# Experts 1 to 7 of a top-2 mixture computed on gathered blocks of 256 rows in place of all 1024 tokens

### What is the reference?

```python
# x after attention: 1024 tokens x 128; E = 8 experts, F = 512, TOP_K = 2
n = layer_norm(x, g1, be1)
x = res + n + (n @ mix_w + mix_b)
res = x
n = layer_norm(x, g2, be2)
flat = n.reshape(-1, D)
probs = jax.nn.softmax(flat @ router_w, axis=-1)
topw, topi = jax.lax.top_k(probs, TOP_K)
combine = jnp.sum(jax.nn.one_hot(topi, E, dtype=flat.dtype) * topw[..., None], axis=1)
h = jax.nn.silu(jnp.einsum('td,edf->tef', flat, w1) + b1)
y = jnp.einsum('tef,efd->ted', h, w2) + b2
out = jnp.einsum('te,ted->td', combine, y)
return res + out.reshape(B, S, D)
```

### What was edited?

Expert 0 stays dense. For experts 1 to 7 the tokens are put into lists. A mask of the two chosen experts goes through 9 small matmuls that give each token its rank in each expert's list. All 16 queue issues of GpSimd (8 token tiles, first and second choice) write rows of 132 floats (128 features, token number, first choice) to a zeroed DRAM buffer with room for 1024 rows for each expert. Then 14 blocks of 256 rows are read back: one for each of the 7 experts, and 7 whose expert and place are worked out on VectorE and read into SyncE's registers; their weights are copied inside SBUF. A block is transposed, goes through up, Silu and down in 256-column matmuls, is transposed back and scattered to a second DRAM buffer by token number. At the end that buffer is loaded and added with the two probabilities.

The block constants, and GpSimd's program after the norms (the wait for the lists' slots follows all eight weight splits):

```diff
+PAGE, PAGES, ROW = 256, 4, 132
+NDYN = (2 * TOK) // PAGE - 1
+NBLK = NX - ND + NDYN
+NIN, NOUT = 4, 3
...
+            for e in range(4, NX):
+                w_low(e)
+
+            pool.wait_ge(s["z_xs"], 16)
+            pool.wait_ge(s["v_slot"], 1)
...
+            for t in range(NT):
+                for kth in range(2):
+                    pool.indirect_dma_start(
+                        out=xs_dram, out_offset=bass.IndirectOffsetOnAxis(ap=slot_i[:, kth, t:t + 1], axis=0),
+                        in_=zrow[:, t, :], in_offset=None, bounds_check=SLOTS - 1, oob_is_err=False
+                    ).then_inc(s["sc_x"], 16)
+
+            pool.wait_ge(s["z_ys"], 16)
+            for b in range(NBLK):
+
+                pool.wait_ge(s["v_id"], b + 1)
+                pool.wait_ge(s["v_yrow"], b + 1)
+                for i in range(2):
+                    pool.indirect_dma_start(
+                        out=ys_dram, out_offset=bass.IndirectOffsetOnAxis(ap=id_i[:, b % NOUT, i:i + 1], axis=0),
+                        in_=yrow[:, b % NOUT, i], in_offset=None, bounds_check=2 * TOK - 1, oob_is_err=False
+                    ).then_inc(sc_y[b % NOUT], 16)
```

SyncE, up to the first block, and its weights for the last seven:

```diff
+            sp.wait_ge(s["t_pv"], NT)
+            sp.wait_ge(s["sc_x"], 2 * NT * 16)
+            load_block(0)
+            for b in range(NBLK):
+                if b + 1 < NBLK:
+                    load_block(b + 1)
...
+                if NX - ND + 2 <= b + 1 < NBLK:
+                    load_weights(b + 1, 0)
+                if b >= NX - ND + 2:
+                    load_weights(b, 1)
```

VectorE: the end of expert 0, the helpers of a block and their order:

```diff
+            for n in range(CH - 1):
+                h_low(n)
+            w_high(5)
+            h_low(CH - 1)
+            w_high(6)
+            w_high(7)
...
+            def block_in_low(b):
+
+                dve.wait_ge(s["a_n2b"], 2 * b + 2)
+                dve.tensor_tensor(n2b_lo[:, b % 2], n2b[:, b % 2], n2b_hi[:, b % 2].bitcast(F32), ALU.subtract
+                                  ).then_inc(s["v_n2b"], 1)
+
+            def block_ids(b):
+
+                dve.wait_ge(ld_in[b % NIN], 16 * (b // NIN + 1))
+                if b >= NOUT:
+                    dve.wait_ge(sc_y[b % NOUT], 32 * (b // NOUT))
+                mine = float(NX - ND - b) if b < NX - ND else dyn_rank[:, b - (NX - ND):b - (NX - ND) + 1]
+                k.then(dve.tensor_scalar(second[:, b % 2], xin[:, b % NIN, :, E + 1], mine, float(TOK),
+                                         ALU.not_equal, ALU.mult))
+                dve.scalar_tensor_tensor(out=id_i[:, b % NOUT], in0=xin[:, b % NIN, :, E], scalar=4096.0,
+                                         in1=second[:, b % 2], op0=ALU.add, op1=ALU.add).then_inc(s["v_id"], 1)
+
+            def block_low(b, pair):
+
+                n = 2 * b + pair
+                dve.wait_ge(s["a_h"], n + 1)
+                if b >= 2:
+                    dve.wait_ge(s["t_d"], b - 1)
+                hi, lo = pair_of(h_hi, n), pair_of(h_lo, n)
+                f = h_f[:, n % 2, 0:512]
+                dve.tensor_scalar(hi, f, 1.0, None, ALU.mult).then_inc(s["v_hh"], 1)
+                dve.wait_ge(s["v_hh"], n + 1)
+                dve.tensor_tensor(lo, f, hi.bitcast(F32), ALU.subtract).then_inc(s["v_h"], 1)
+
+            def block_rows(b):
+
+                dve.wait_ge(s["t_out"], b + 1)
+                if b >= NOUT:
+                    dve.wait_ge(sc_y[b % NOUT], 32 * (b // NOUT))
+                dve.tensor_copy(yrow[:, b % NOUT], ps[:, 5, 0:PAGE].rearrange("p (i d) -> p i d", d=E)
+                                ).then_inc(s["v_yrow"], 1)
+
+            block_in_low(0)
+            block_ids(0)
+            for b in range(NBLK):
+                block_low(b, 0)
+                if b == 0:
+                    add_dense(ND - 1, 0)
+                if b == 1:
+                    add_dense(ND - 1, 1)
+                if b >= 2:
+                    block_rows(b - 2)
+                if b + 1 < NBLK:
+                    block_in_low(b + 1)
+                    block_ids(b + 1)
+                block_low(b, 1)
+                if b == 1:
+                    dynamic_blocks()
+            block_rows(NBLK - 2)
+            block_rows(NBLK - 1)
```

TensorE's order of the blocks:

```diff
+                for c in (2 * pair, 2 * pair + 1):
+                    o = ps[:, n % 4, PAGE * (c % 2):PAGE * (c % 2) + PAGE]
+                    cols = slice(128 * c, 128 * c + 128)
+                    pe.matmul(o, lo[:, cols], n2b_hi[:, b % 2], start=True, stop=False)
+                    pe.matmul(o, hi[:, cols], n2b_hi[:, b % 2], start=False, stop=False)
+                    m = pe.matmul(o, hi[:, cols], n2b_lo[:, b % 2], start=False, stop=True)
...
+            block_in(0)
+            for b in range(NBLK):
+                block_up(b, 0)
+                if b + 1 < NBLK:
+                    block_in(b + 1)
+                if b == 0:
+                    dense_tokens(ND - 1, 0)
+                if b >= 1:
+                    block_down(b - 1, 0)
+                if b == 1:
+                    dense_tokens(ND - 1, 1)
+                if b >= 2:
+                    block_out(b - 2)
+                block_up(b, 1)
+                if b >= 1:
+                    block_down(b - 1, 1)
```

More of the change, by code:

```diff
@@ L136, in build @@
         m_full = sb("m_full", [128, S])
-        topx_hi = sb("topx_hi", [128, NH, S], F32R)
-        topx_lo = sb("topx_lo", [128, NH, S], F32R)
+        topx = sb("topx", [128, 2, NH * S], F32R)
+        topx_hi, topx_lo = (topx[:, i].rearrange("p (h s) -> p h s", s=S) for i in range(2))
         em = sb("em", [128, 4, 2, NH])
@@ new lines, in build @@
+        nth = sb("nth", [128, NDYN])
+        expert_no = sb("expert_no", [128, NX])
+        opened = sb("opened", [128, NX * 3])
+        place = sb("place", [128, NX * 3])
+        nones = sb("nones", [128, NX * 3])
+        spare = dec[:].rearrange("p a n -> p (a n)")
+        same, taken, at_row = (spare[:, 168 * i:168 * i + 168].rearrange("p (k c) -> p k c", k=NDYN) for i in range(3))
+        of_e = sb("of_e", [128, NDYN, NX])
+        of_n = sb("of_n", [128, NDYN, NX])
+        dyn_f = sb("dyn_f", [128, 2, NDYN])
@@ new lines, in build @@
+        dyn_i = sb("dyn_i", [128, 2, NDYN], mybir.dt.int32)
+        dyn_rank = sb("dyn_rank", [128, NDYN])
+        b1_of = spare[:, 504:728].rearrange("p (k c e) -> p k c e", k=NDYN, c=FC)
+        b1_dyn = sb("b1_dyn", [128, NDYN, FC])
+        b2_of = sb("b2_of", [128, NDYN, NX])
+        b2_dyn = sb("b2_dyn", [128, NDYN])
+        second = sb("second", [128, 2, 2])
+        id_i = sb("id_i", [128, NOUT, 2], mybir.dt.int32)
+        raw = sb("raw", [128, 2, 2 * F])
+        y2 = raw[:].rearrange("p k (t d) -> p k t d", d=E)
@@ L220, in build, with blocks_before, weights_of, pair_of @@
         ld_ctx = [s["ld_ctx0"], s["ld_ctx1"]]
+        ld_in = [s[f"ld_in{n}"] for n in range(NIN)]
+        ld_wd = [[s["ld_wu0"], s["ld_wu1"]], [s["ld_wn0"], s["ld_wn1"]]]
+        ld_y = [s["ld_y0"], s["ld_y1"]]
+        sc_y = [s[f"sc_y{n}"] for n in range(NOUT)]
+        def blocks_before(n, m, b):
+            return sum(c % m == n for c in range(b))
+        def weights_of(b):
+            if b < NX - ND:
+                return w_hi[:, ND + b], w_lo[:, ND + b]
+            k = b - (NX - ND)
+            return wd[:, k % 2, 0], wd[:, k % 2, 1]
+        def pair_of(h, n):
+            return h[:, n // 2 % HB, 512 * (n % 2):512 * (n % 2) + 512]
+        def first_bias(b, c):
+            if b < NX - ND:
+                return vecs_t[:, FC * (ND + b) + c:FC * (ND + b) + c + 1]
+            return b1_dyn[:, b - (NX - ND), c:c + 1]
+        def second_bias(b):
+            if b < NX - ND:
+                return vecs_t[:, B2_AT + ND + b:B2_AT + ND + b + 1]
+            return b2_dyn[:, b - (NX - ND):b - (NX - ND) + 1]
         def u_half():
@@ L275, in load_next @@
+            for e in range(2, NX):
                 sp.wait_ge(s["v_whi"], e - 1)
                 sp.wait_ge(s["p_wlo"], e - 1)
[L277 to L288, removed]
@@ L290, in _, with load_block @@
-            with sp.Fori(2, NX // 2) as i:
-                for slot in range(2):
-                    load_next(2 * i + slot, slot)
+                load_raw(sp, e, e % 2)
+            def load_block(b):
+                if b >= NIN:
+                    sp.wait_ge(s["t_in"], b - NIN + 1)
+                    sp.wait_ge(s["v_id"], b - NIN + 1)
+                if b < NX - ND:
+                    at = (ND + b) * PAGES * PAGE
+                    rows = xs_dram[at:at + PAGE, :]
+                else:
+                    k = b - (NX - ND)
+                    at = sp.value_load(dyn_i[0:1, 0, k:k + 1], min_val=0, max_val=SLOTS - PAGE)
+                    rows = xs_dram[bass.ds(at, PAGE), :]
+                sp.dma_start(xin[:, b % NIN], rows.rearrange("(i p) w -> p i w", p=128)).then_inc(ld_in[b % NIN], 16)
@@ new lines, in load_weights @@
+            def load_weights(b, part):
+                k = b - (NX - ND)
+                if k >= 2:
+                    if part:
```

(251 more changed lines are left out.)

414 lines of the change are left out of this document (165 added, 249 removed).

### What does the profiler show before the change?

The page is one execution under the profiler, slowest core; times in us unless marked ns, Lnnn a source line. Parts: engine busy times, 40 slices in busy tenths (PEclk is TensorE's granted clock), DMA queues, the critical chain, the costliest instruction groups (busy, mean ns, idle before and its releaser), DMA issues.

```text
span 168.3 us, 2550 instructions
## 1 busy us (share of the span) xinstructions
PE 151.6 (90%) x879; PEld 114.3 (68%) x879; DVE 120.6 (72%) x265; ACT 95.6 (57%) x131; POOL 35.3 (21%) x44
## 2 busy tenths in 40 slices
PE   0969689999999989969999989989999899999970
PEld 0359665777655857747888868868678688688760
DVE  1798394549599786893865895893984967958881
ACT  4062131224226577996586866858678676768700
POOL 7850000460306400000160410500500502300000
PEclk9995558999999999999999999999999999999998
DMA  4992000044000000000299640040040000000006
GB/s 136 220 239 74 0 6 0 0 129 125 4 0 2 2 0 0 4 0 0 39 440 432 222 125 0 0 125 0 0 125 0 0 0 0 4 0 0 0 2 125
DMA packets 11540, 10.84 MB, mean 64 GB/s; under 512 B 1749, under 2 KB 10242, under 8 KB 11274
## 3 DMA queue, kind: packets, MB, share of 16 engines
q1 hardware_dynamic: 10474, 10.19, 20.4%
q10 hardware_dynamic: 1056, 0.52, 1.2%
HBM read 10.15 MB, written 0.56 MB: 64 GB/s over the span
## 4 chain that ended last, share of the span: by engine, by line
PE 57%; DVE 21%; ACT 10%; issue 7%; DMA 3%; DVEq 1%; SPq 0%; ACTq 0%
DVE h_lo L858 10%; PE ps L1245 6%; PE ps L1247 5%; PE ps L1246 5%; PE ps L1075 4%; PE ps L997 4%; ACT h_hi L515 4%; PE ps L1020 4%; PE ps L1168 4%; PE ps L1169 4%; PE ps L1170 4%; DMA comb_all<-in_x 3%; DVE part_all L910 2%; PE ps L1058 2%; PE ps L1044 2%
## 5 line engine op out<-in xcount | busy, mean ns | idle before, releaser
L858 DVE TENSOR_TENSOR h_lo<-h_f,h_hi 128x1024 fp32r<-128x1024 f32 x30 | 43.3, 1447 | 14.0 <-ACT h_hi L515 14.0
L511 ACT ACTIVATE h_f<-ps,b_now 128x1024 f32<-128x1024 f32 x30 | 33.6, 1120 | 22.7 <-PE ps L1170 17.4
L361 POOL TENSOR_TENSOR w_lo<-raw,w_hi 128x1024 fp32r<-128x1024 f32 x8 | 20.2, 2526 | 92.2 <-DVE w_hi L683 92.2
L515 ACT ACTIVATE h_hi<-ps,b_now 128x1024 fp32r<-128x1024 f32 x30 | 33.3, 1110 | 0.0
L1245 PE MATMUL ps<-h_hi,w_hi 128*128 128x512 f32 x64 | 26.1, 408 | 2.0 <-DVE h_lo L858 2.0
L1168 PE MATMUL ps<-n_hi,w_hi 128*128 128x512 f32 x64 | 25.5, 398 | 1.4 <-ACT h_hi L515 1.4
L1247 PE MATMUL ps<-h_lo,w_hi 128*128 128x512 f32 x64 | 25.3, 396 | 0.0
L1169 PE MATMUL ps<-n_hi,w_lo 128*128 128x512 f32 x64 | 25.3, 395 | 0.0
L1246 PE MATMUL ps<-h_hi,w_lo 128*128 128x512 f32 x64 | 25.2, 394 | 0.0
L1170 PE MATMUL ps<-n_lo,w_hi 128*128 128x512 f32 x64 | 25.0, 390 | 0.0
L997 PE MATMUL ps<-ident_bf 128*128 128x512 bf16 x46 | 14.2, 446 | 3.8 <-ACT ident_bf L392 3.8
(11 more groups left out here) (185 smaller groups left out, 207.7 us busy)
## 6 DMA issues: line engine op xcount, KB each, us to landing
raw<-in_L_ffn_w SPq DMA_DIRECT2D x16, 256.0 KB, 3.1
comb_all<-comb_dram SPq DMA_DIRECT2D x1, 3072.0 KB, 11.5
comb_all<-comb_dram SPq DMA_DIRECT2D x1, 1024.0 KB, 4.4
comb_all<-in_ctx ACTq DMA_DIRECT2D x2, 256.0 KB, 5.0
comb_all<-in_x SPq DMA_DIRECT2D x2, 256.0 KB, 4.2
x<-in_x SPq DMA_DIRECT2D x2, 256.0 KB, 5.4
out<-y SPq DMA_DIRECT2D x4, 128.0 KB, 2.5
onw<-n_L_xattn_outnorm_weight SPq DMA_DIRECT2D x1, 64.0 KB, 3.7
```

The source lines that it names most:

```text
L361: pool.tensor_tensor(w_lo[:, slot, :], raw[:, slot, :], w_hi[:, slot, :].bitcast(F32), ALU.subtract).then_inc(s["p_wlo"], 1)
L511: act.activation(h_f[:, g % 2, :], src, ACT.Silu, bias=bias)
L515: act.activation(h_hi[:, g % 4, :], src, ACT.Silu, bias=bias).then_inc(s["a_hi"], 1)
L858: dve.tensor_tensor(h_lo[:, g % 4, :], h_f[:, g % 2, :], h_hi[:, g % 4, :].bitcast(F32), ALU.subtract).then_inc(s["v_lo"], 1)
```

### How long did it take before?

| | |
|---|---|
| median of 3 runs | 172.08 us |
| the profiled execution | 170.34 us, span 168.3 us |
| TensorE busy | 151.6 us (90%), 879 matmuls |
| VectorE busy | 120.6 us (72%) |
| ScalarE busy | 95.6 us (57%) |
| GpSimd busy | 35.3 us (21%) |
| mean granted TensorE clock | 0.955 |
| first matmul of the expert stage | 65.87 us |

### What was predicted before the run?

TensorE bounds the kernel before, but waits for list building and, in each block, for scatters come ahead: 112 (block 0 starts) + 12 (first blocks) + 88 (eleven blocks) + 13 (end) = 225, plus 2 outside the span: 227 us, range 197 to 256.

### What happened to the run time?

Change in run time: +43.4%.

The changed kernel takes 246.69 us (median of four runs) against 171.97 us (also four runs). One of the four runs was a slow one, at 278.14 us, and the ratio leaves it out. The ratio is 1.434, 95% interval 1.418 to 1.449: 43% slower. The profiled execution took 245.66 us, its span is 243.6 us.

A forecast was written before the change was run, and what follows sets the result against it.

The forecast's parts named there:

- both waits that were named: Ahead of the arithmetic: building the lists, block 0 near 112 us; in each block, VectorE's wait for scatters, some 8 us a block.
- two terms of the sum: In 112 + 12 + 88 + 13 = 225 us: block 0's start, 112 us, and the end after the blocks, some 13 us.
- the start of block 0: After the routing: first scatter near 88 us, sixteen at 1.2 us, landing and reading back about 5 us: near 112 us.
- the tail: After the blocks: the last rows out, the reload, the sum and the store, some 13 us.
- the saved arithmetic: TensorE's matmuls: some 90 us before, 11 + 40 us at best after; alone it would save 35 to 40 us.
- The rival that the copies of weights inside SBUF pace the last seven blocks: Set for the run without weight copies, not the prediction: more than 8 us less, below 238 us; no chance given.
- The forecast's own way to the other side: List scatters and blocks: ids' wait vanishes, 3.6 us a block from 95 us, end about 158 us; faster by over 2% 0.04.

### Why was the prediction right, and which of its terms were off?

The kernel was forecast at 227 us, range 197 to 256, slower with 0.94; it took 246.7 us. The direction held, the time lies in the range, and both waits that were named were there; two terms of the sum were too small.

- **The main cause: VectorE waits in line for a scatter that has only just been asked for.** The forecast said that each block would hold VectorE's own work and then, in series, two scatters and a landing, as result rows and ids have only three buffers. So it is: VectorE copies out the rows of block b-2, GpSimd scatters them, and the ids of block b+1 (the row numbers that its results go to) need the buffer that this scatter reads. The trace has 11 such waits, 48.1 us. With four buffers in place of three, and nothing else, the kernel took 217.3 us, 29 us less; with ids of their own for every block, 217.6 us. That is the largest piece of the 75 us lost that a run took away. The forecast gave 8 us a block over 11 blocks, 88 us, of which 3.6 us were VectorE's work and 4.5 us scatters and landing; the ids of the third block were made at 132.4 us and those of the last at 219.3, which is 86.9 us, or 7.9 each: 4.4 us of idle time and 3.5 us for the rest.
- **The second cause: TensorE has nothing to do while the lists are built.** The forecast had it idle from about 85 to 112 us; it was idle for 28.4 us, from 91.9 to 120.3. Sixteen scatters run from 96.3 to 116.7 us, with landing and reading back behind them. The forecast put them at 1.2 us each, a figure that no trace showed at that time; they take 1.28 us each. Of this stretch, 9.0 us are GpSimd's order: with the scatters put ahead of the last three weight splits the kernel took 237.7 us. The 20 us of scatters themselves were timed only in the trace; no run took them away.
- **Term too small: the start of block 0.** It was forecast at 112 us and was 120.3, and all of the 8.3 us were lost before the first list scatter, which came at 96.3 us and not at 88. Of them 5.8 us were lost before the expert stage, which the forecast took as unchanged: the first up matmul moved from 65.87 to 71.64 us. GpSimd has five weight splits in that part, against two before, and VectorE their other halves, 0.6 to 0.7 us each in the chain of waits. They cost more where a small VectorE operation meets GpSimd's subtraction: a 128x128 addition took 2.45 us (0.28 in the kernel before) and left the chain 1.4 us behind; a 128x4 operation took 2.28 us, from 61.02 to 63.30, while GpSimd's ran from 60.93 to 63.27. No run separated these shares. The other 2.5 us lie between the first up matmul and the first list scatter. GpSimd's splits there weren't longer than forecast (2.34 to 2.37 us against 2.5), but the last subtraction of expert 0 took 3.08 us beside one of them, where the others took about 1.2, and the last split waited 1.9 us for its load.
- **Term too small: the tail.** 13 us were forecast after the last ids, and 24.3 were needed (219.3 to 243.6). Three blocks were still on their way: six scatters stood in a row on GpSimd from 222.8 to 230.2 us, and from the last landing at 231.4 us the reload (3.5 us from issue to landing), 16 additions on VectorE and the store took 12.2 us.
- **Why the saved arithmetic brings nothing.** The forecast put the saving at 35 to 40 us if arithmetic alone counted. The 336 matmuls of 256 columns run 0.12 us apart at full clock, as forecast, but 0.21 us apart at half clock, which is granted after the idle stretch and again in many of the waits (0.54 in one block's window); the mean over the kernel fell from 0.955 to 0.78. TensorE's busy time hardly fell, from 151.6 to 144.1 us. In the blocks the lower clock goes with the waits: with ids of their own for every block and no weight copies, blocks came 3.8 us apart with the clock at 1.00 and TensorE busy for 14.07 of 15.13 us. The Trainium skill (TensorE: Matmul & The Clock Gate, Part 1: The HAM clock gate) describes two levels, 1.2 and 2.4 GHz, of which an idle engine gets the lower. The trace agrees: 0.50 of full speed was granted from 105 to 120 us, when no matmul ran.
- **The rival that the copies of weights inside SBUF pace the last seven blocks falls** for the changed kernel: without them (the last seven blocks then multiply by other experts' weights than the lists ask for) it took 243.0 us, 3.7 us less, which is barely clear of noise. But it was second in line. With ids of their own for every block and the copies in place 211 us were expected and 217.6 measured; with such ids and no copies it was 205.5. While VectorE's wait stood, most of SyncE's work (0.5 us to issue a copy, 0.5 and 0.2 us for the register reads before each two, and the load of the next rows behind them) was hidden.
- **The forecast's own way to the other side,** scatters at a few tenths of a us and no wait before the ids, so that blocks take 3.6 us from 95 us on and the kernel ends at about 158 us, was off in its first half: a scatter takes 1.28 us, and block 0 started at 120.3 us. The second half came near: with the wait and the copies gone a block took 3.8 us. The kernel still took 205.5 us.
- **What stays open:** with all three out of the way (VectorE's wait, the weight copies, and the order of the scatters, which was worth 9.0 and 8.4 us in two pairs of runs) some 197 us are left, worked out as 205.5 less 8.4 and not run. That is still above 172 us, and the list scatters, the front part and the tail would have to account for it; they were not tried one by one.

### What carries over to other kernels?

When a ring of buffers is reused by an engine that works in order, count the steps between asking for the transfer that frees a buffer and waiting for it: with a result two blocks behind and a wait one block ahead, as here, three buffers put no block between the two and four put one; the missing buffer cost 29 us of 247. Price a gather by what stands still while the lists are built, not by the arithmetic that it removes. After removing a wait, look at the queue next in line (here SyncE's issues): its price was about 3.7 us with the wait in place and 12.1 us without.

### What did the hardware show that was not expected?

VectorE and GpSimd hold each other up. Two places in the timeline of the kernel after:

```profile
60.93 2.34 POOL L497 TENSOR_TENSOR w_lo<-raw,w_hi 128x1024 fp32r<-128x1024 f32 x1
61.02 2.28 DVE L754 TENSOR_SCALAR rs_h<-rs_in 128x4 f32<-128x4 f32 x1
...
86.71 2.36 POOL L497 TENSOR_TENSOR w_lo<-raw,w_hi 128x1024 fp32r<-128x1024 f32 x1 [23.44 <-DVE w_hi L869]
87.07 3.08 DVE L1041 TENSOR_TENSOR h_lo<-front,h_hi 128x1024 fp32r<-128x1024 f32 x1 [0.44 <-ACT h_hi L667]
```

The first VectorE operation has a median of 0.17 us and the second takes 1.23 us on its own; both end only after GpSimd's. The Trainium skill (SBUF — State Buffer, SBUF: two separate sides) says that the two engines share one pair of ports, which whichever starts first holds for its whole instruction while the other blocks; of VectorE's operations this holds for those in a two-port mode and, against a GpSimd operation that reads SBUF, for those with two inputs in SBUF. The trace agrees: 61.02 + 2.28 = 63.30 us, against GpSimd's end at 63.27.

The scatters' price hardly varies: 0.97 us in nearly all of the 44 of a run, 1.23 us for the first and at most 1.32 us for single others. Two stand out: in the two runs that issued the list scatters early, one scatter each took 1.57 and 1.93 us. Both started while VectorE was at a subtraction of 1024 columns with a weight split of 1024 columns behind it, and both ended 0.2 us after that split; scatters that started shortly before such an operation took 0.97 or 0.98 us.
